# Attention scores from two float32r parts in two row halves, in a cross-attention and expert-FFN kernel

**Trace summary.** The page is one execution under the profiler, slowest core; times in us unless marked ns, Lnnn a source line. Parts: engine busy times, 40 slices in busy tenths (PEclk is TensorE's granted clock), DMA queues, the critical chain, the costliest instruction groups (busy, mean ns, idle before and its releaser), DMA issues.

```text
span 839.7 us, 13801 instructions
## 1 busy us (share of the span) xinstructions
PE 801.4 (95%) x4459; PEld 334.5 (40%) x4459; DVE 619.2 (74%) x824; ACT 527.3 (63%) x999; POOL 68.8 (8%) x84
## 2 busy tenths in 40 slices
PE   5978999999989999999899999999999998989998
PEld 4633333333323333333233333333333233558998
DVE  2899888788868887888778788888888654866331
ACT  2534677777757777776667777766777667246440
POOL 4244430000000000000000000000000000016000
PEclk9989899999989999999899999999999999989999
DMA  8697900000010000000000000010000000030001
GB/s 237 153 247 199 338 21 27 20 7 21 8 28 1 23 5 27 1 27 20 10 3 25 20 7 21 7 27 1 8 1 8 0 7 1 8 106 2 26 33 45
DMA packets 30390, 37.30 MB, mean 44 GB/s; under 512 B 4535, under 2 KB 25344, under 8 KB 30320
## 3 DMA queue, kind: packets, MB, share of 16 engines
q1 hardware_dynamic: 28638, 33.91, 14.2%
q0 software_dynamic: 720, 2.33, 0.8%
q10 hardware_dynamic: 962, 0.14, 0.1%
HBM read 20.60 MB, written 13.31 MB: 40 GB/s over the span
## 4 chain that ended last, share of the span: by engine, by line
PE 84%; DVE 8%; DMA 4%; issue 1%; ACT 1%; SPq 1%; DVEq 0%; ACTq 0%
PE ps L1159 24%; PE ps L1146 23%; PE ps L1131 22%; DVE half_max L889 5%; PE ps L1333 2%; PE ps L1332 2%; PE ps L1331 2%; PE ps L1311 2%; PE ps L1316 2%; PE ps L1312 2%; DMA r_p<-in_ctx 2%; PE ps L1195 2%; DMA r_kq<-q_terms 1%; PE ps L1067 1%; PE ps L1179 1%
## 5 line engine op out<-in xcount | busy, mean ns | idle before, releaser
L889 DVE TENSOR_REDUCE half_max<-ps 128x1 f32<-128x802 f32 x512 | 487.2, 988 | 109.3 <-PE ps L1131 108.2
L754 ACT ACTIVATE r_p<-ps 128x512 f32<-128x512 f32 (+1 forms) x832 | 432.0, 602 | 167.3 <-PE ps L1146 167.0
L1131 PE MATMUL ps<-r_kq 96*128 96x401 bf16 x1024 | 266.5, 344 | 13.7 <-DVE half_max L889 5.0
L1146 PE MATMUL ps<-r_kq 98*128 98x512 bf16 (+1 forms) x832 | 265.0, 390 | 2.5 <-ACT r_p L754 2.1
L1159 PE MATMUL ps<-r_p,v_all 128*32 128x512 f32 (+1 forms) x1664 | 222.1, 607 | 0.4
L1131 PEld LDWEIGHTS ps<-r_kq 96*128 96x128 bf16 x1024 | 81.2, 99 | 240.9 <-DVE half_max L889 165.4
L1146 PEld LDWEIGHTS ps<-r_kq 98*128 98x128 bf16 (+1 forms) x832 | 81.1, 100 | 140.9 <-ACT r_p L754 88.9
L659 POOL TENSOR_TENSOR xs<-xs,b_row 128x256 f32<-128x256 f32 x16 | 17.3, 1120 | 640.2 <-DMA b_row<-in_L_ffn_b 640.2
L1159 PEld LDWEIGHTS ps<-r_p,v_all 128*32 128x32 f32 (+1 forms) x1664 | 33.1, 108 | 61.0 <-ACT r_p L754 28.9
L1036 DVE TENSOR_TENSOR hid<-r_c,hid 128x512 fp32r<-128x512 f32 x32 | 25.0, 794 | 34.6 <-ACT hid L787 34.3
L800 ACT ACTIVATE r_c<-ps,b_sb 128x512 f32<-128x512 f32 x32 | 21.9, 688 | 26.3 <-PE ps L1316 23.9
(11 more groups left out here) (112 smaller groups left out, 412.6 us busy)
## 6 DMA issues: line engine op xcount, KB each, us to landing
r_kq<-q_terms SPq DMA_DIRECT2D x16, 384.0 KB, 3.4
r_kq<-k_terms SPq DMA_DIRECT2D x4, 1200.8 KB
q_terms<-r_q SPq DMA_DIRECT2D x8, 384.0 KB, 6.8
k_terms<-r_c SPq DMA_DIRECT2D x4, 600.4 KB, 8.9
xs<-in_x SPq DMA_DIRECT2D x4, 512.0 KB, 11.9
q_terms<-r_q SPq DMA_DIRECT2D x8, 256.0 KB, 7.1
xs<-in_x POOLq DMA_DIRECT2D x1, 2048.0 KB, 11.5
r_c<-r_c SPq DMA_DIRECT2D x64, 32.0 KB
```

What stands on the lines that cost most here:

```text
L754: act.activation(probs[0:rows, s % PR, j, :], ps[0:rows, e % NE, :], ACT.Exp, scale=SCALE).then_inc(prob_s, 1)
L889: dve.reduce_max(half_max[:, g, j * TQ + t, half:half + 1], ps[:, bank:bank + 2, 0:MW], AX.XY).then_inc(max_s, 1)
L1131: last = pe.matmul(ps[:, bank + k, 0:MW], qbuf[0:KR, g, j, t * P:(t + 1) * P], kpack[0:KR, g * HG + j, o:o + MW], start=True, stop=True)
L1146: pe.matmul(ps[0:rows, e % NE, :], kpack[0:ROWS, g * HG + j, kt * P:kt * P + rows], qbuf[0:ROWS, g, j, :], start=True, stop=True).then_inc ...
```

**Timings so far.**

| | us |
|---|---|
| Time, median of 3 (840.19 to 844.98) | 844.04 |
| Profiled execution: span | 839.7 |
| TensorE busy | 801.4 |
| VectorE busy | 619.2 |
| ScalarE busy | 527.3 |
| GpSimd busy | 68.8 |

**Reference program.**

```python
q = layernorm(x) @ wq + bq; k = ctx @ wk + bk; v = ctx @ wv + bv    # split into 16 heads of 16
score = einsum('bhqd,bhkd->bhqk', q, k) / 4
x = x + (softmax(score) @ v) @ wo + bo
y = layernorm(x)
e = argmax(y.mean(tokens) @ Wr + br)
x = x + relu(y @ W1[e] + b1[e]) @ W2[e] + b2[e]
```

**Modification.** q and k are split into two float32r parts (h, l). Three terms of 16 rows are stacked (48 rows per head instead of 96), even heads on partitions 0 to 47 and odd heads on 64 to 111, each with its two rows of maxima or ones behind (50 rows). A maximum item is now one quarter of the keys (402 columns) of two heads, one in each half of the rows, instead of two quarters of one head; VectorE reduces the two banks to two values instead of one. The number of items, products and steps, and their order, stay.

```diff
-    TERMS_Q = "hmlhmh"
-    TERMS_K = "hhhmml"
+    TERMS_Q = "hlh"
+    TERMS_K = "hhl"
     NT = len(TERMS_Q)
     KR = NT * D
     ROWS = KR + 2
+    HALF = 64
+    NP = H // 2
+    GP = HG // 2
+    NQ = 4
-    MW = 401
-    MO = [0, 400, 800, 1200]
+    MW = 402
+    MO = [0, 400, 800, 1199]
...
-        r_kq = sb("r_kq", [P, H * KEYS + NG * HG * QC], bf16)
+        r_kq = sb("r_kq", [P, NP * KEYS + NP * QC], f32r)
...
             def load_k(g):
 
-                sp.dma_start(kpack[0:KR, g * HG:(g + 1) * HG, :],
-                             k_dram[g * HG * D:(g + 1) * HG * D, :, :].rearrange("(j d) t k -> (d t) j k", j=HG)
-                             ).then_inc(left_s[g], 16)
+                src = k_dram[g * HG * D:(g + 1) * HG * D, :, :].rearrange("(j a d) t k -> a (d t) j k", j=GP, a=2)
+                for a in range(2):
+                    sp.dma_start(kpack[HALF * a:HALF * a + KR, g * GP:(g + 1) * GP, :].bitcast(fp32),
+                                 src[a]).then_inc(left_s[g], 16)
...
             def load_rows(g):
 
+                n = GP * TQ
                 for s in range(2):
-                    sp.dma_start(qbuf[KR + s:KR + s + 1, g, :, :].rearrange("a j (t q) -> a (j t) q", t=TQ),
-                                 neg_rows[s * HG * TQ:(s + 1) * HG * TQ, g, :]).then_inc(rows_s[g], 16)
+                    for a in range(2):
+                        row = HALF * a + KR + s
+                        sp.dma_start(qbuf[row:row + 1, g * GP:(g + 1) * GP, :].bitcast(fp32).rearrange(
+                                         "o j (t q) -> o (j t) q", t=TQ),
+                                     neg_rows[(2 * s + a) * n:(2 * s + a + 1) * n, g, :].bitcast(fp32)
+                                     ).then_inc(rows_s[g], 16)
...
                 dve.wait_ge(high_s, i + 1)
-                link(dve.tensor_tensor(s, s, part[:, 0, b, o:o + w], ALU.subtract))
-                link(dve.tensor_copy(part[:, 1, b, o:o + w], s))
-                dve.tensor_tensor(part[:, 2, b, o:o + w], s, part[:, 1, b, o:o + w],
+                dve.tensor_tensor(part[:, 1, b, o:o + w], s, part[:, 0, b, o:o + w].bitcast(fp32),
                                   ALU.subtract).then_inc(parts_v, 1)
...
-                _, j, t, half = item
-                dve.reduce_max(half_max[:, g, j * TQ + t, half:half + 1], ps[:, bank:bank + 2, 0:MW],
-                               AX.XY).then_inc(max_s, 1)
+                _, j, t, quarter = item
+                dve.reduce_max(part_max[:, unit % 2, :, j, t, quarter], ps[:, bank:bank + 2, 0:MW],
+                               AX.X).then_inc(max_s, 1)
...
-                for k in range(2):
-                    o = MO[2 * half + k]
-                    last = pe.matmul(ps[:, bank + k, 0:MW], qbuf[0:KR, g, j, t * P:(t + 1) * P],
-                                     kpack[0:KR, g * HG + j, o:o + MW], start=True, stop=True)
+                o = MO[quarter]
+                for a in range(2):
+                    half = slice(HALF * a, HALF * a + KR)
+                    last = pe.matmul(ps[:, bank + a, 0:MW], qbuf[half, g * GP + j, t * P:(t + 1) * P],
+                                     kpack[half, g * GP + j, o:o + MW], start=True, stop=True)
                 last.then_inc(mrow_s, 1)
...
-                pe.matmul(ps[0:rows, e % NE, :], kpack[0:ROWS, g * HG + j, kt * P:kt * P + rows],
-                          qbuf[0:ROWS, g, j, :], start=True, stop=True).then_inc(score_s, 1)
+                pair, a = divmod(g * HG + j, 2)
+                half = slice(HALF * a, HALF * a + ROWS)
+                pe.matmul(ps[0:rows, e % NE, :], kpack[half, pair, kt * P:kt * P + rows],
+                          qbuf[half, pair, :], start=True, stop=True).then_inc(score_s, 1)
```

More of the change, by code:

```diff
@@ L80, in cross_attention_then_expert_ffn @@
     KO = [sum(KN[:n]) for n in range(len(KN))]
-    MW = 401
-    MO = [0, 400, 800, 1200]
-    assert MO[-1] + MW == KEYS and all(b - a <= MW for a, b in zip(MO, MO[1:]))
+    MW = 402
+    MO = [0, 400, 800, 1199]
+    assert len(MO) == NQ and MO[-1] + MW == KEYS and all(b - a <= MW for a, b in zip(MO, MO[1:]))
     PR = 4
@@ L164, in cross_attention_then_expert_ffn @@
         w2_high = over("r_p", 4 * (2 * CB * FF + FT * C), "w2_high", [P, FT, C], f32r)
-        r_q = sb("r_q", [P, 3 * CB * TOK], bf16)
-        q_part = r_q[:, :].rearrange("p (s b t) -> p s b t", s=3, b=CB)
-        xn2 = r_q[:, 0:2 * TT * C].bitcast(fp32).rearrange("p (t c) -> p t c", t=TT)
+        QR = 3
+        r_q = sb("r_q", [P, 2 * CB * QR * QC])
+        q_part = over("r_q", 0, "q_part", [P, 2, CB, QR * QC], f32r)
+        xn2 = r_q[:, 0:TT * C].rearrange("p (t c) -> p t c", t=TT)
         x_low = over("r_q", 0, "x_low", [P, NC, CB, QC], f32r)
-        r_c = sb("r_c", [P, CB * TOK + NG * QC])
-        k_part = r_c[:, :].bitcast(bf16)[:, 0:3 * CB * KEYS].rearrange("p (s b k) -> p s b k", s=3, b=CB)
+        r_c = sb("r_c", [P, max(CB * TOK + NG * QC, 2 * CB * KEYS)])
+        k_part = over("r_c", 0, "k_part", [P, 2, CB, KEYS], f32r)
         att = r_c[:, 0:CB * TOK].rearrange("p (b t) -> p b t", b=CB)
         hid_raw = r_c[:, 0:4 * QC].rearrange("p (s q) -> p s q", s=4)
-        att_raw = r_c[:, CB * TOK:].rearrange("p (g q) -> p g q", g=NG)
+        att_raw = r_c[:, CB * TOK:CB * TOK + NG * QC].rearrange("p (g q) -> p g q", g=NG)
         xs = sb("xs", [P, TT, C])
@@ L201, in cross_attention_then_expert_ffn @@
         eps_sb = sb("eps_sb", [P, 1])
-        half_max = sb("half_max", [P, NG, HG * TQ, 2])
+        part_max = sb("part_max", [P, 2, 2, GP, TQ, NQ])
         neg = sb("neg", [P, NG, HG * TQ])
         neg_part = sb("neg_part", [P, NG, 2, HG * TQ], bf16)
-        neg_rows = sb("neg_rows", [2 * HG * TQ, NG, P], bf16)
+        neg_rows = sb("neg_rows", [2 * HG * TQ, NG, P], f32r)
         tok_st = sb("tok_st", [P, CB, NC, 6])
@@ L349, in wait_split @@
             eng.wait_ge(parts_p if pool else parts_v, sum((x in BY_POOL) == pool for x in range(i + 1)))
+        UNIT = GP * TQ * NQ
         def plan(first, last):
@@ L356, in plan @@
             for i in range(first, last):
-                n, t, half = i // (2 * TQ), i // 2 % TQ, i % 2
-                items.append((n // HG, n % HG, t, half))
+                unit, r = divmod(i, UNIT)
+                items.append((unit, r // (NQ * TQ), r // NQ % TQ, r % NQ))
                 if turn is not None:
@@ L363, in plan @@
                         turn = None
-                if i % (2 * TQ * HG) == 2 * TQ * HG - 1:
-                    turn, wait = n // HG, TURN_AFTER
+                if r == UNIT - 1:
+                    turn, wait = unit, TURN_AFTER
             if turn is not None:
@@ L417, in span @@
         def span(kind, n):
-            return (KO[n], KN[n]) if kind == "k" else (n * QC, QC)
+            return (KO[n], KN[n]) if kind == "k" else (n % QR * QC, QC)
         @block.sync
@@ L453, in runs @@
             def runs(terms):
-                return [("hml".index(p), terms.index(p), terms.count(p)) for p in "hml"]
+                return [("hl".index(p), terms.index(p), terms.count(p)) for p in "hl"]
             def store_k(b, part, rows, stored):
@@ L460, in store_k @@
                 sp.dma_start(k_dram[b * P + rows.start:b * P + rows.stop, t:t + count, :],
-                             k_part[rows, part:part + 1, b, :].broadcast_to([rows.stop - rows.start, count, KEYS])
-                             ).then_inc(stored, 16)
+                             k_part[rows, part:part + 1, b, :].bitcast(fp32).broadcast_to(
+                                 [rows.stop - rows.start, count, KEYS])).then_inc(stored, 16)
             def load_k(g):
-                sp.dma_start(kpack[0:KR, g * HG:(g + 1) * HG, :],
-                             k_dram[g * HG * D:(g + 1) * HG * D, :, :].rearrange("(j d) t k -> (d t) j k", j=HG)
-                             ).then_inc(left_s[g], 16)
+                src = k_dram[g * HG * D:(g + 1) * HG * D, :, :].rearrange("(j a d) t k -> a (d t) j k", j=GP, a=2)
+                for a in range(2):
+                    sp.dma_start(kpack[HALF * a:HALF * a + KR, g * GP:(g + 1) * GP, :].bitcast(fp32),
+                                 src[a]).then_inc(left_s[g], 16)
             def store_q(n, b):
@@ L473, in store_q @@
                 cols, rows = slice(n * QC, (n + 1) * QC), slice(b * P, (b + 1) * P)
-                for t, parts in ((0, 3), (3, 2), (5, 1)):
-                    sp.dma_start(q_dram[rows, t:t + parts, cols], q_part[:, 0:parts, b, cols]).then_inc(qout_s[n], 16)
+                here = slice(n % QR * QC, n % QR * QC + QC)
+                for t, parts in ((0, 2), (2, 1)):
+                    sp.dma_start(q_dram[rows, t:t + parts, cols],
+                                 q_part[:, 0:parts, b, here].bitcast(fp32)).then_inc(qout_s[n], 16)
             def load_q(g, col):
                 src = q_dram[g * HG * D:(g + 1) * HG * D, :, bass.ds(col, QC)]
```

(95 more changed lines are left out.)

21 lines of the change are left out of this document (7 added, 14 removed).

**Outcome.** New time over old: 1.073, so slower.

| | before | after |
|---|---|---|
| Time, median, us | 844.51 (840.19 to 847.83) | 907.37 (899.40 to 953.58) |
| Profiled execution: span, us | 839.7 | 905.7 |
| Mean granted clock | 0.976 | 0.885 |
| Two steps at the full clock, median, us | 5.83 | 5.77 |

The ratio is 1.073 (95% interval 1.066 to 1.079): slower by 7%. The highest of the four times belongs to an execution that spent still more of its time at the lower clock (mean 0.821) and is left out of the ratio. The page of the changed kernel: the clock and busy rows, the chain by line, the costliest groups.

A forecast was written before the change was run, and what follows sets the result against it. The prediction took TensorE to bound the stretch from 90 to 682 us, with VectorE next. From 844 us it took 60 for TensorE's relief and 3 for the start, giving 781 us, range 762 to 822 us.

The forecast's parts named there:

- TensorE bounds the stretch: From 90 to 682 us TensorE is the limit: busy 585 of 592 us, against 471 on VectorE and 419 on ScalarE.
- The halves run side by side: Neighbouring products in opposite array halves overlap: maximum products 93 us less, scores about 65, TensorE some 160 us less.
- The type itself costs nearly nothing: float32r products with 512 columns start 0.23 to 0.24 us apart with own weights, so float32r adds almost no time.
- I count two thirds of it: 60 us: Of at most 90 us gain in the stretch, 60 come through; waits for maxima and exponentials block each other.
- VectorE as the next limit: After TensorE's relief, 512 reductions of 0.95 us, about 471 us plus some 30 at the end, hold the stretch at about 500.
- The route given for a slower kernel: Halves do not overlap and 1856 products each cost about 0.018 us more: 33 us added, 877 us; slower had chance 0.11.
- The start gains 2 to 3 us: At the start, splitting into two parts takes one subtraction instead of three operations, DRAM bytes unchanged: 2 to 3 us less.

**Why the prediction was wrong.**

The main cause of the measured 7% is TensorE's clock. The changed kernel runs 208 us of its 905.7 at 1.2 GHz, the kernel before 40 of 839.7. The four chunks of queries hold 144 us of that difference, and at 5.77 us for two steps at the full clock and 9.13 at the lower these cost about 53 us, of the 66 us by which the profiled spans differ. The clock is low because the products use 48 and 50 rows where they used 96 and 98. Two runs show that the rows do this. The kernel before with only three stacked terms (48 and 50 rows, nothing else moved in the loop, TensorE busy for 99%) took 1338 us and stayed at 1.2 GHz for 1116 us in a row. The changed kernel with the same products extended by rows that add nothing, to 62 and 64, took 632 us for the four chunks instead of 678 in its profiled execution, at the same 5.77 us for two steps at the full clock; the kernel before takes 627. By the median times, and with the 7.9 us that filling the rows costs at the start added back, the gain is less, some 32 us of the 51 that the chunks had lost. Whether the new waits of TensorE hold part of the rest was not tested apart: with its work in another order the changed kernel had more waits, took 940 us and spent more time at the lower clock.

Point by point:

- "TensorE bounds the stretch" was right: it was busy for 585 of 592 us.
- "The halves run side by side" was right. The maximum products fell from 22% of 839.7 us in the chain to 12% of 905.7 us (185 to 109 us), at a lower clock. At the full clock, a pair of maximum products takes as little as 0.19 us in the chain, against 0.34 to 0.45 before, and two steps hold 0.95 us of them instead of 1.93. The scores, for which the prediction had a third less, fell from 1.90 to 1.54 us in two steps, a fifth. The Trainium skill, page "TensorE: Matmul & The Clock Gate", section "Part 3: Packing small matmuls — row/col tiling", says that products in different row groups run at the same time; this trace agrees.
- "The type itself costs nearly nothing" was not tested apart. As to the clock, the type is not needed for the loss: with 48 rows in bfloat16 the clock was at its worst. The weight loads of the maximum products took 204 ns instead of 99 on average; what that costs no run shows.
- "I count two thirds of it: 60 us" was the first step that failed. Of a gain of 90 us two thirds were to come through. In the chain, maximum and score products took 1.34 us less in two steps, 1.18 us of exponentials took their place, and 0.06 us of the 5.83 us came through. The fourth score of a step waits for the exponential of the first, since there are three score banks: 1.08 us from the first to the fourth, which the kernel before filled with 0.99 us of its own products and the changed one with about 0.6 us. With exponentials of half the columns two steps fell to 5.49 us. The wait was named in the prediction but its size was guessed as a share of the gain. It could have been read from the kernel before: its products between the two scores only just cover the loop, and the weight loads of its scores already waited 88.9 us for exponentials.
- VectorE as the next limit, with about 471 us of work, was never reached: VectorE was busy for 489.5 of the 678 us of the chunks.
- The clock did not stand in the prediction at all, and that is the step that turned the sign: the sum took durations at the full clock for granted and put the cost of a lower clock at nothing, where it measured about 53 us in the chunks. The route given for a slower kernel, that the halves do not overlap, was not what happened.
- "The start gains 2 to 3 us" was wrong: the first exponential came 8.7 us later. In the chain before it stand loads of the maximum rows of 4.8 us after four issues in place of two, and stores to DRAM of 6.7 us in place of 5.0; their shares were not taken apart by a run. The stretch from the last exponential to the FFN, which the prediction left as it was, grew by 5.5 us: 20 of its 33.7 us were at the lower clock, against 6 of 28.2 before, and the products that the kernel issues there only to keep the clock up (L1268, over 48 rows now as well, 96 before) stand in the chain with 5.20 and 5.42 us.

The same page of the Trainium skill, section "What's actually happening", says that the clock follows how busy the engine has been. By that rule alone a kernel whose TensorE is busy for 99% of the time should be at the full clock; with 48 rows it stayed at 1.2 GHz, so here the measurement decides: busy time alone does not tell it, and the rows in use count. In its last stretch that clock came back twice, each time right behind eight products in a row over all 128 rows and 128 columns.

Why the clock falls at one moment of the changed kernel and not at another stays open. In its second chunk it fell at 380 us, after waits of 0.64 us for the maximum rows and of 0.26 us for an exponential, and came back for good only at 459 us, while TensorE was busy without a gap from 390 to 430 us. And one extra product over 128 rows before each maximum item of the changed kernel did not help: it took 1221 us, with 786 us at the lower clock in its profiled execution, while the same products over 48 rows left it at 911 us with 189. So "more rows in use" is not yet a rule that tells the time at the lower clock; the reason was not settled.

**What to carry to other kernels.**

Before halving the rows of products that keep TensorE's clock up, ask what the clock will do: the same columns over half the rows may run at 1.2 GHz even with no gap. Where rows are spare, filling them with rows that add nothing, with zeros in one operand even, gave back some 32 us here; do it if the fill costs less than that, and compare the mean granted clock of both kernels before comparing single lines of their profiles. And read from the timeline how long a ring of buffers takes and how much of it the present work covers; where the cover is just complete, time saved inside the ring comes back as a wait.

**What the runs showed of the hardware that was not expected.**

- A stream of bfloat16 products over 48 and 50 rows with TensorE busy for 99% of 1096 us was granted 1.2 GHz for 1116 us in a row; the same stream over 96 and 98 rows was at 1.2 GHz for 6.8 us at the start of three of the four chunks and for 3.4 us near the end of the last, and else at 2.4 GHz.
- Rows added to reach 62 and 64 brought the time at the lower clock down from 188 to 223 us to 99 to 127 us with 1 and -1 in q, and to 92 to 147 us with zeros in q: the addressed rows count, and no effect of the data in q shows.
- Adding products of 128 rows to products of 48 in two halves lengthened the time at the lower clock from 210 to 786 us; adding the same products over 48 rows left it at 189 us. Yet eight products in a row over 128 rows and 128 columns (3.46 us) stood right before the return of the clock in the kernel with 48 rows, and eight more (3.39 us) before its second return.
